# Attention scores in whole blocks of four PSUM banks in place of units of three, and a feed-forward layer in quarter steps

## The chip, the cores and the metric

The kernel runs on the 8 NeuronCores of one Trainium2 chip. Each core computes 512 of the 4 x 1024 rows of the output, and reads the 1024 rows of its sequence for that. The metric is the device time of the slowest core, in microseconds; the time before is the median of 3 runs.

## What is computed

A pre-norm transformer layer in fp32. There are 16 heads of 8 channels; queries and keys are the normed rows themselves, scaled per channel, and the values are the normed rows.

```python
def attn(x, rotation, entangle):                 # x: [4, 1024, 128]
    x = x.reshape(B, T, 16, 8).transpose(0, 2, 1, 3)
    q, k, v = x * rotation[None, :, None, :], x * entangle[None, :, None, :], x
    w = softmax(einsum('bhid,bhjd->bhij', q, k) / sqrt(8), axis=-1)
    return einsum('bhij,bhjd->bhid', w, v).transpose(0, 2, 1, 3).reshape(B, T, 128)

def ffn(x, fast_b, w_fc, w_proj, u, v, gate):     # bitlinear: x @ (ternary weights * row scale).T
    h = bitlinear(x, w_fc) + gate * (x @ v.T @ fast_b.T @ u.T)
    r = maximum(h, 0.0)
    return bitlinear(r * r, w_proj)

x = x + attn(layernorm(x), rotation, entangle)
x = x + ffn(layernorm(x), fast_b, w_fc, w_proj, u, v, gate)
```

## The kernel before, in words

**Tiling.** The 16 heads are four groups of four (HEADS). A score pass multiplies, for the four heads of a group, 32 rows of keys by the core's queries; the heads sit in the four row groups of TensorE, and each head's 128 x 512 scores fill one PSUM bank. ScalarE makes E = exp(scores) from PSUM to SBUF (L480). A value product (`pv`, L608 to L627) multiplies E by the values and a column of ones, four heads in the four column groups of TensorE, and adds up over the 8 key tiles in one bank (`o_bank`, bank 7). Bank 6 is `aux_ps`, in which everything else is made in turn: transposes, low-rank products, the first half's FFN.

**Outputs and results.** Group 0 and group 1 are computed for all 512 queries, groups 2 and 3 for 256 at a time (OUTPUTS, six in all). Two outputs share `o_bank` and make one result (RESULTS, three). When a result is complete, VectorE copies it out (`evacuate`, L994), TensorE transposes it (`transpose_output`, L638), and VectorE divides by the sums and adds it to the rows (`add_attention`). The next result's first `pv` waits for that copy (`s_ev`).

**First ring.** Group 0's 8 key tiles go through a ring of seven banks, 0 to 6, four banks a tile; exps are of one to three banks, as they lie side by side. TensorE issues some `pv` pieces (half of 512 queries each) behind each tile, by the table BEHIND_TILE.

**Units.** Groups 1 to 3 are 24 blocks of four banks (BLOCKS): 8 of one key tile with 512 queries, then 16 of two key tiles with 256. Their 96 banks are taken in order as 32 units of three (UNITS), in a ring of six banks, two units. `score(u)` (L589 to L606) writes a unit, whatever block its banks belong to, and one exp reads it; the last unit's exp is in two, by columns. E has 21 slots.

**The order on TensorE** is written out by hand (L733 to L744):

```python
for u in range(len(UNITS)):
    pe.wait_ge(s_E, FIRST_EXPS[TILES] + u + 1)
    if u + BUFFERS < len(UNITS):
        score(u + BUFFERS)
    first_values(BEHIND_UNIT.get(u, 0))
    other_work(u)
    for b in DONE_BY[u]:
        ...
            pv(G, jt)
```

So behind the exp of unit u come the scores two units on, then rest pieces of group 0, then other work by the tables LOW_RANK_AT, OUT_AT, W_AT, FFN_T_AT and FFN_H_AT (numbers are units): four low-rank steps (`low_rank_step`, L646 to L652), transposes of results (L638) and of weights (L663), the FFN transposes (L670), the FFN's first layer in two halves (`hidden_half`, L674), and then `pv` of the blocks whose last bank is in unit u. ScalarE works through the list EXPS and waits only for scores (`s_S`).

**VectorE** works in program order too (L1072 to L1086): `low_rank_factors` (two copies, then the two halves of the low-rank product, L1028), `evacuate(0)`, `add_attention(0)`, `centre_weights`, two weight copies, `evacuate(1)`, `add_attention(1)`, the FFN's statistics, `hidden_relu` for two halves (L1060, L1062), `evacuate(2)`, and the tail.

Of the kernel before, what the change touches and what calls it, by code (L numbers as in the profile page):

```python
# [21 lines left out]
TILES = T // P  # L22
# [11 lines left out]
PAIRS = (H - HG) // 2  # L34
GP = HG // 2
HALF = 512
UNIT_BANKS = 3
BUFFERS = 2

# [34 lines left out]
def width_of(G):  # L74
    return P * len(OUTPUTS[G][1])
# [16 lines left out]
def first_slots(jt):  # L92
    return [(HG * jt + h) % E_BANKS for h in range(HG)]


def first_runs(jt):

    banks, runs = first_banks(jt), [[0], [1]]
    for h in range(2, HG):
        if banks[h] == banks[h - 1] + 1:  # L100
            runs[-1].append(h)
        else:
            runs.append([h])
    return runs
# [5 lines left out]
SEQUENCE = [(b, h) for b in range(len(BLOCKS)) for h in range(HG)]  # L110
UNITS = [range(at, at + UNIT_BANKS) for at in range(0, len(SEQUENCE), UNIT_BANKS)]
LAST_UNIT = len(UNITS) - 1
SEQUENCE_BANK, SEQUENCE_SLOT = 3, 12


def bank_of(s):
    return (SEQUENCE_BANK + s) % RING


def slot_of(s):  # L120
    return (SEQUENCE_SLOT + s) % E_BANKS

DONE_BY = {u: [b for b in range(len(BLOCKS)) if (HG * b + HG - 1) // UNIT_BANKS == u] for u in range(len(UNITS))}


EXPS = [(first_banks(jt)[run[0]], len(run), first_slots(jt)[run[0]], slice(0, HALF), jt + 1) for jt in range(TILES) for run in first_runs(jt)]
# [19 lines left out]
BEHIND_FIRST_UNIT, BEHIND_RING = 1, 2  # L150
BEHIND_UNIT = {0: 2, 2: 1}
W_AT = [16, 20]
FFN_T_AT = 25
FFN_H_AT = [27, 29]
WARM_UP = [12, 2, 1, 2]


def build(nc, x_in, rot, ent, fast_b, w_fc, w_proj, u_in, v_in, gate, out):
    with ExitStack() as ctx:
# [8 lines left out]
        def bank(i):  # L168
            return psum[:, HALF * i:HALF * (i + 1)]
# [329 lines left out]
        def _(pe):  # L499
# [89 lines left out]
            def score(u):  # L589
                places = [(s, *SEQUENCE[s]) for s in UNITS[u]]  # L590
                for _, b, h in places:
                    G, tiles = BLOCKS[b]
                    g, _ = OUTPUTS[G]
                    if h == 0 and tiles[0] == 0:
                        pe.wait_ge(s_moved[g - 1], 16 * 2 * GP)
                for i in range(QN):
                    for s, b, h in places:
                        G, tiles = BLOCKS[b]
                        if i == len(tiles):
                            continue  # L600
                        g, q = OUTPUTS[G]
                        width, rows, jt = width_of(G), slice(QUAD_ROWS * h, QUAD_ROWS * (h + 1)), tiles[i]
                        last = nc.tensor.matmul(bank(bank_of(s))[:, width * i:width * (i + 1)],  # L603
                                                KT[rows, g - 1, P * jt:P * (jt + 1)], QT[rows, g - 1, P * q[0]:P * q[0] + width],
                                                start=True, stop=True, tile_position=(QUAD_ROWS * h, 0))
                last.then_inc(s_S, 1)  # L606
# [66 lines left out]
            def hidden(f, c, ps):  # L673
                return nc.tensor.matmul(ps, W1[:, P * c:P * (c + 1)], fT[:, f, :], start=True, stop=True)  # L674
# [1 line left out]
            def project(f, t, c, ps):  # L676
                return nc.tensor.matmul(ps, relu2[:, f, c, P * t:P * (t + 1)], W2[:, c, :], start=c == 0, stop=c == HC - 1)  # L677

            def hidden_half(i, ps):
                pe.wait_ge(s_fTc, 1)  # L680
                for j in range(HC // 2):
                    last = hidden(0, HC // 2 * i + j, ps[:, QW * j:QW * (j + 1)])
                last.then_inc(s_fc, 1)

            def other_work(n):
                if n in LOW_RANK_AT:
                    low_rank_step(LOW_RANK_AT.index(n))
                if n in OUT_AT:
                    r = OUT_AT.index(n)
                    pe.wait_ge(s_ev, r + 1)  # L690
                    take_aux((s_att, r + 1))
                    transpose_output(r, aux_ps)
                if n in W_AT:
                    transpose_weights(W_AT.index(n))
                if n == FFN_T_AT:
                    take_aux((s_fTc, 1))
                    ffn_transpose(0, ffn_ps)
                if n in FFN_H_AT:
                    i = FFN_H_AT.index(n)
                    take_aux((s_relu, 1 + i))  # L700
                    hidden_half(i, aux_ps)
# [24 lines left out]
            pe.wait_ge(s_E, FIRST_EXPS[TILES - 1])
            score(0)
            first_values(BEHIND_FIRST_UNIT)
            pe.wait_ge(s_E, FIRST_EXPS[TILES])
            score(1)  # L730
            first_values(BEHIND_RING)

            for u in range(len(UNITS)):  # L733
                pe.wait_ge(s_E, FIRST_EXPS[TILES] + u + 1)
                if u + BUFFERS < len(UNITS):
                    score(u + BUFFERS)
                first_values(BEHIND_UNIT.get(u, 0))
                other_work(u)
                for b in DONE_BY[u]:
                    G, tiles = BLOCKS[b]  # L740
                    for i, jt in enumerate(tiles):
                        if u == LAST_UNIT:
                            pe.wait_ge(s_E, FIRST_EXPS[TILES] + u + 1 + i)
# [382 lines left out]
```

## Time and profile before

| | |
|---|---|
| median of 3 runs | 87.04 us (86.84 to 87.11) |
| profiled execution | 86.97 us |
| its span on the slowest core (core 3) | 85.3 us (other cores 84.6 to 85.2) |
| TensorE busy | 75.8 us (89%) |
| ScalarE busy | 68.7 us (81%), of which exps of three banks in the units 49.9 |
| VectorE busy | 39.7 us (47%) |
| GpSimd busy | 19.8 us (23%) |
| chain that ended last | TensorE 73% of the span (`pv`, L622: 34%; scores, L603: 14%), ScalarE 7%, VectorE 7% |

The chain follows the program back from its last instruction, at each step to what released it. Up to 13 us the rows are loaded, normed and transposed; the first ring runs to about 28 us, the units to 75.6 us; the rest is the second half's FFN and the output. Times of the rows are from the start of the span. The profiler writes TensorE's fp32 product as two instructions, so 8 products are 16; the ends of pipelined products are modelled, so the start of the next row tells more than the duration.

### The profile page before, as it was taken

The page shows a single profiled execution, that of the slowest core. Times are in us where ns is not written, and L with a number is a line of the kernel's source. Part 1 is how long each engine was busy: PE and PEld are TensorE (multiplying, and loading weights), DVE is VectorE, ACT ScalarE, POOL GpSimd, SP SyncE. Part 2 cuts the span into 40 slices and gives each one's busy share as a digit, 9 for nine tenths or more (in the row PEclk, how much of TensorE's full clock was granted, in tenths as well). Part 3 has the DMA queues.
Part 4 walks back from the last instruction along what each step waited for, and adds up shares of the span by engine and source line. Part 5 has one row for each costly group of instructions (what it writes and reads, how often), then busy time and mean ns, then how long its engine had stood idle before and what let it go on. Part 6 is the DMA issues. An engine that isn't in the chain of part 4 may idle for free.

```text
span 85.3 us, 1891 instructions; the slowest of 8 cores (84.6 to 85.3 us)
## 1 busy us (share of the span) xinstructions
PE 75.8 (89%) x782; PEld 35.5 (42%) x782; DVE 39.7 (47%) x116; ACT 68.7 (81%) x67; POOL 19.8 (23%) x40
## 2 busy tenths in 40 slices
PE   2977768599999999999989799999999999999960
PEld 1324312223233343232443355554555556567950
DVE  4888999999910000031030269510315606629650
ACT  1968608999999999999998899999998997901620
POOL 5567030082899991000000000000000000000030
PEclk9999999999999999999999999999999999999999
DMA  0948200288896975000000000000000000000004
GB/s 2 210 70 163 76 0 12 27 96 171 137 146 151 141 179 79 0 0 0 4 8 0 0 0 0 8 0 0 0 8 0 0 0 0 8 0 0 0 0 123
DMA packets 3803, 3.87 MB, mean 45 GB/s; under 512 B 1472, under 2 KB 2896, under 8 KB 3792
## 3 DMA queue, kind: packets, MB, share of 16 engines
q1 hardware_dynamic: 3360, 3.39, 21.7%
q10 hardware_dynamic: 432, 0.33, 1.9%
q8 instruction: 8, 0.13, 0.6%
q14 instruction: 3, 0.02, 0.1%
HBM read 1.09 MB, written 0.26 MB: 16 GB/s over the span
## 4 chain that ended last, share of the span: by engine, by line
PE 73%; ACT 7%; DVE 7%; DMA 5%; issue 3%; POOL 2%; SPq 0%; DVEq 0%; ACTq 0%
PE psum L622 34%; PE psum L603 14%; PE psum L544 9%; ACT E L480 7%; PE psum L674 5%; DMA X<-in_x 5%; PE psum L677 3%; POOL rstd L414 2%; PE psum L638 2%; PE psum L663 1%; DVE o_sb L994 1%; PE psum L652 1%; PE psum L670 1%; DVE XT L880 1%; DVE XN L820 1%
## 5 line engine op out<-in xcount | busy, mean ns | idle before, releaser
L480 ACT ACTIVATE E<-psum 128x1536 f32<-128x1536 f32 (+3 forms) x49 | 57.4, 1269 | 2.1 <-PE psum L603 1.7
L622 PE MATMUL psum<-E,V 128*32 128x256 f32 (+1 forms) x440 | 34.0, 421 | 0.6 <-DVE o_sb L994 0.5
L622 PEld LDWEIGHTS psum<-E,V 128*32 128x32 f32 x440 | 11.2, 109 | 14.1 <-issue 6.1
L603 PE MATMUL psum<-QT,KT 32*128 32x256 f32 (+1 forms) x160 | 15.7, 360 | 0.1
L603 PEld LDWEIGHTS psum<-QT,KT 32*128 32x128 f32 x160 | 8.4, 182 | 14.6 <-ACT E L480 8.4
L450 POOL TENSOR_TENSOR y<-projected,X 128x256 f32<-128x256 f32 x1 | 0.7, 721 | 49.3 <-ACT projected L492 49.3
L544 PE MATMUL psum<-Q_with_shift,K 32*128 32x512 f32 x56 | 8.0, 640 | 1.5 <-ACT E L480 1.2
L503 PE MATMUL psum<-warm 128*128 128x512 bf16 x17 | 5.9, 493 | 1.5 <-DVE warm L790 1.5
L1022 DVE COPY uT<-psum 16x512 f32<-16x512 f32 x1 | 0.7, 679 | 13.9 <-PE psum L646 13.9
L480 ACT ACTIVATE E<-psum,shift_all 128x512 f32<-128x512 f32 (+1 forms) x2 | 2.1, 1112 | 3.2 <-PE psum L709 3.2
L544 PEld LDWEIGHTS psum<-Q_with_shift,K 32*128 32x128 f32 x56 | 2.2, 182 | 5.4 <-ACT E L480 4.9
L677 PE MATMUL psum<-W,relu 128*128 128x128 f32 x32 | 4.3, 278 | 0.0
L674 PE MATMUL psum<-fT,W 128*128 128x256 f32 x16 | 4.3, 398 | 0.0
L677 PEld LDWEIGHTS psum<-W,relu 128*128 128x128 f32 x32 | 4.0, 191 | 0.5 <-issue 0.4
L1055 DVE COPY W<-psum 128x512 f32<-128x512 f32 x2 | 1.4, 692 | 5.6 <-PE psum L663 5.6
L428 POOL COPY V<-XN 128x128 f32<-128x128 f32 (+1 forms) x6 | 2.0, 378 | 8.5 <-DVE QS L922 4.7
L503 PEld LDWEIGHTS psum<-warm 128*128 128x128 bf16 x17 | 2.0, 124 | 4.0 <-issue 2.2
L994 DVE COPY o_sb<-psum 128x256 f32<-128x256 f32 (+1 forms) x3 | 1.5, 514 | 4.1 <-PE psum L622 4.1
L445 POOL TENSOR_TENSOR w_above<-w_above,w_below 128x512 f32<-128x512 f32 x2 | 2.9, 1470 | 1.7 <-DVE w_below L986 1.7
L484 ACT COPY fT<-psum 128x256 f32<-128x256 f32 x1 | 0.4, 372 | 3.6 <-PE psum L670 3.6
L414 POOL TENSOR_TENSOR rstd<-var,neg_half 128x2 f32<-128x2 f32 x4 | 2.8, 701 | 1.7 <-DVE var L809 1.7
L1060 DVE TENSOR_SCALAR relu<-psum 128x512 f32<-128x512 f32 x2 | 1.4, 692 | 3.7 <-PE psum L674 3.7
(113 smaller groups left out, 77.9 us busy)
## 6 DMA issues: line engine op xcount, KB each, us to landing
KT<-KS SPq DMA_DIRECT2D x6, 256.0 KB, 4.8
QT<-QS SPq DMA_DIRECT2D x6, 128.0 KB, 4.9
X<-in_x SPq DMA_DIRECT2D x2, 128.0 KB, 3.4
X<-in_x ACTq DMA_DIRECT2D x2, 128.0 KB, 3.6
w_fc<-in_L_ffn_w_fc SPq DMA_DIRECT2D x1, 256.0 KB, 4.2
w_proj<-in_L_ffn_w_proj SPq DMA_DIRECT2D x1, 256.0 KB, 4.6
out<-y SPq DMA_DIRECT2D x1, 128.0 KB, 1.8
out<-y SPq DMA_DIRECT2D x1, 64.0 KB, 1.7
```

Of the source, the lines that this page charges most:

```text
L414: nc.gpsimd.tensor_tensor(out=rstd[:, tiles], in0=var[:, tiles], in1=neg_half[:, 0:STEP], op=ALU.pow).then_inc(s_rstd, 1)
L428: last = nc.gpsimd.tensor_copy(V[:, :, HG * g:HG * (g + 1), :][:, :, slots, at:at + D], channels)
L445: nc.gpsimd.tensor_tensor(out=o, in0=x, in1=z, op=op).then_inc(s_step, 1)
L480: nc.scalar.activation(E[:, at:at + banks, columns], scores[:, :, columns], ACT.Exp, bias=shift_all[:, 0:1] if n < UNSHIFTED else 0.0).the ...
L503: nc.tensor.matmul(ps, warm[:, 0:P], warm[:, :], start=True, stop=True)
L544: last = nc.tensor.matmul(bank(at), K0[rows, P * jt:P * (jt + 1)], queries[rows, :], start=True, stop=True, tile_position=(QUAD_ROWS * h, 0))
L603: last = nc.tensor.matmul(bank(bank_of(s))[:, width * i:width * (i + 1)], KT[rows, g - 1, P * jt:P * (jt + 1)], QT[rows, g - 1, P * q[0]:P ...
L622: last = nc.tensor.matmul(o_bank[VW * h:VW * (h + 1), columns], V[:, jt, HG * g + h, :], E[:, at, width * i + of_unit.start:width * i + of ...
L638: last = nc.tensor.transpose(ps[:, P * t:P * (t + 1)], o_sb[r % 2][:, P * t:P * (t + 1)], ident[:, :])
L674: return nc.tensor.matmul(ps, W1[:, P * c:P * (c + 1)], fT[:, f, :], start=True, stop=True)
L677: return nc.tensor.matmul(ps, relu2[:, f, c, P * t:P * (t + 1)], W2[:, c, :], start=c == 0, stop=c == HC - 1)
L994: nc.vector.tensor_copy(o_sb[r % 2][:, 0:width], o_bank[:, P * tiles[0]:P * tiles[0] + width]).then_inc(s_ev, 1)
```

## The change

Scores are made by whole blocks. Block 0 takes four banks of the first ring's seven as a ninth tile would; blocks 1 to 23 go through six banks, four at a time. Each block has two exps of two banks (block 0 one of one bank and one of three), the last block four, by columns. TensorE's loop runs over 24 blocks in place of 32 units: behind the first exp of block b come the scores of block b + 1, then pieces of the first values (now with blocks 0 to 2 of group 1 in halves, too), the other work, and the `pv` of block b - 1. The FFN's first layer for the first half comes in four steps of one chunk. E has 20 slots. The numbers in OUT_AT, W_AT, FFN_T_AT and FFN_H_AT are set anew; those in LOW_RANK_AT stay, and now count blocks. VectorE's program is unchanged.

```diff
-FIRST_RING, FIRST_AT, RING = 7, 6, UNIT_BANKS * BUFFERS
-E_BANKS = 21
+FIRST_RING, FIRST_AT, RING = 7, 6, 6
+E_BANKS = 20
...
+def block_banks(b):
+    if b == 0:
+        return first_banks(TILES)
+    return [(HG * (b - 1) + h) % RING for h in range(HG)]
...
-EXPS += [(bank_of(unit[0]), UNIT_BANKS, slot_of(unit[0]), columns, TILES + u + 1) for u, unit in enumerate(UNITS)
-         for columns in ([slice(0, HALF)] if u < LAST_UNIT else [slice(0, QW), slice(QW, HALF)])]
+EXPS += [(block_banks(b)[h], 2, block_slots(b)[h], columns, TILES + b + 1) for b in range(1, len(BLOCKS))
+         for columns in ([slice(0, HALF)] if b < LAST_BLOCK else [slice(0, QW), slice(QW, HALF)]) for h in (0, 2)]
...
-OUT_AT = [12, 23]
+OUT_AT = [10, 17]
 LOW_RANK_AT = [4, 6, 8, 9]
...
-BEHIND_FIRST_UNIT, BEHIND_RING = 1, 2
-BEHIND_UNIT = {0: 2, 2: 1}
-W_AT = [16, 20]
-FFN_T_AT = 25
-FFN_H_AT = [27, 29]
+BEHIND_BLOCK = [2, 2, 2, 3, 3]
+W_AT = [13, 15]
+FFN_T_AT = 18
+FFN_H_AT = [19, 20, 21, 22]
...
-            def hidden_half(i, ps):
+            def hidden_chunk(c):
+
+                if c % 2 == 0:
+                    take_aux((s_relu, 1 + c // 2))
                 pe.wait_ge(s_fTc, 1)
-                for j in range(HC // 2):
-                    last = hidden(0, HC // 2 * i + j, ps[:, QW * j:QW * (j + 1)])
-                last.then_inc(s_fc, 1)
+                last = hidden(0, c, aux_ps[:, QW * (c % 2):QW * (c % 2 + 1)])
+                if c % 2 == 1:
+                    last.then_inc(s_fc, 1)
...
-            pe.wait_ge(s_E, FIRST_EXPS[TILES - 1])
+            pe.wait_ge(s_E, FIRST_EXPS[TILES - 1] + 1)
             score(0)
-            first_values(BEHIND_FIRST_UNIT)
-            pe.wait_ge(s_E, FIRST_EXPS[TILES])
-            score(1)
-            first_values(BEHIND_RING)
-
-            for u in range(len(UNITS)):
-                pe.wait_ge(s_E, FIRST_EXPS[TILES] + u + 1)
-                if u + BUFFERS < len(UNITS):
-                    score(u + BUFFERS)
...
+            first_values(BEHIND_BLOCK[0])
+
+            for b in range(len(BLOCKS)):
+
+                pe.wait_ge(s_E, exps_of_blocks(b) + 1)
+                if b < LAST_BLOCK:
+                    score(b + 1)
+                if b + 1 < len(BEHIND_BLOCK):
+                    first_values(BEHIND_BLOCK[b + 1])
+                other_work(b)
+                if b > PIECES_OF_BLOCKS:
+                    G, tiles = BLOCKS[b - 1]
+                    pe.wait_ge(s_E, exps_of_blocks(b))
+                    for jt in tiles:
                         pv(G, jt)
+            G, tiles = BLOCKS[LAST_BLOCK]
+            for i, jt in enumerate(tiles):
+                pe.wait_ge(s_E, exps_of_blocks(LAST_BLOCK) + 2 * (i + 1))
+                pv(G, jt)
```

**TensorE around the end of the first result.** Before, from the third low-rank step (L652, the first half of the low-rank product) on; L603 are scores, L622 values (`pv`), L638 the transposes of the first result:

```order
L652 MATMUL psum<-fast_b_v,uT 128x128 x2
L603 MATMUL psum<-QT,KT 128x256 x6
L652 MATMUL psum<-fast_b_v,uT 128x128 x2
L622 MATMUL psum<-E,V 32x512 x4
L603 MATMUL psum<-QT,KT 128x256 x6
L622 MATMUL psum<-E,V 32x512 x4
L603 MATMUL psum<-QT,KT 128x256 x6
L622 MATMUL psum<-E,V 32x256 x8
L603 MATMUL psum<-QT,KT 128x256 x6
L638 MATMUL psum<-ident,o_sb 128x128 x4
```

The same place in the changed kernel; L649 is the low-rank product, L600 scores, L619 values, L635 the transposes:

```order
L649 MATMUL psum<-fast_b_v,uT 128x128 x2
L619 MATMUL psum<-E,V 32x512 x4
L600 MATMUL psum<-QT,KT 128x256 x8
L649 MATMUL psum<-fast_b_v,uT 128x128 x2
L619 MATMUL psum<-E,V 32x256 x8
L600 MATMUL psum<-QT,KT 128x256 x8
L635 MATMUL psum<-ident,o_sb 128x128 x4
```

The last values of the first result (32x512 x4) stood the work of two units behind the second half of the low-rank product; now they stand ahead of it, and the first values of group 2 (32x256 x8) right behind it.

**VectorE at that place**, the same before and after: the two low-rank copies that wait for a product, the copies of its two halves, the evacuation (L994, which waits for `s_pv`) and the start of `add_attention(0)`.

```order
L1022 COPY uT<-psum 16x512 [waits s_low_rank_product]
L1025 TENSOR_SCALAR fast_b_v<-psum,gate_c 16x128 [waits s_low_rank_product,s_low_rank_weights_loaded]
L1028 COPY low_rank<-psum 128x256 [waits s_low_rank_product] x2
L994 COPY o_sb<-psum 128x512 [waits s_pv]
L1004 RECIPROCAL rden<-psum 128x16x2 [waits s_o_transposed]
```

Nothing moved here; the evacuation stands behind the copy of the second half.

**TensorE at the end of the stage.** Before, with the FFN's first layer (L674) in two halves:

```order
L674 MATMUL psum<-fT,W 128x256 x2
L622 MATMUL psum<-E,V 32x256 x8
L603 MATMUL psum<-QT,KT 128x256 x12
L674 MATMUL psum<-fT,W 128x256 x2
L622 MATMUL psum<-E,V 32x256 x24
```

In the changed kernel (L671 is the FFN's first layer):

```order
L671 MATMUL psum<-fT,W 128x256
L619 MATMUL psum<-E,V 32x256 x8
L600 MATMUL psum<-QT,KT 128x256 x8
L671 MATMUL psum<-fT,W 128x256
L619 MATMUL psum<-E,V 32x256 x8
L600 MATMUL psum<-QT,KT 128x256 x8
L671 MATMUL psum<-fT,W 128x256
L619 MATMUL psum<-E,V 32x256 x8
L600 MATMUL psum<-QT,KT 128x256 x8
L671 MATMUL psum<-fT,W 128x256
L619 MATMUL psum<-E,V 32x256 x24
```

One chunk stands in each of the last four iterations that make scores, where two stood in two.

## Rows read from the trace of the kernel before

**Rows 1.** Stretches of the long middle stage: us, busy time of each engine, PEclk
```profile
core 3: us, PE busy (x) PEld busy (x) DVE busy (x) ACT busy (x) POOL busy (x), PEclk, DMA share, GB/s
27.80:46.60 18.80, 18.41 (x176) 6.51 (x172) 1.87 (x4) 18.44 (x14) 4.36 (x4) 1.00 0.25 46
46.60:75.60 29.00, 28.42 (x398) 15.59 (x394) 12.03 (x30) 26.59 (x21) 0.00 (x0) 1.00 0.01 2
```

**Rows 2.** Timeline of TensorE: start, duration, line, out<-in, instructions
```profile
19.74 1.14 PE L544 MATMUL psum<-Q_with_shift,K 32*128 32x512 f32 x8
...
28.94 0.51 PE L603 MATMUL psum<-QT,KT 32*128 32x512 f32 x3
29.38 1.07 PE L622 MATMUL psum<-E,V 128*32 128x256 f32 x16
30.38 0.51 PE L603 MATMUL psum<-QT,KT 32*128 32x512 f32 x3
```

**Rows 3.** Timeline of ScalarE's exps, short windows; shape is the first one's
```profile
19.09 0.60 ACT L480 ACTIVATE E<-psum 128x512 f32<-128x512 f32 x1
...
23.02 1.09 ACT L480 ACTIVATE E<-psum 128x512 f32<-128x512 f32 x2
23.51 1.51 ACT L480 ACTIVATE E<-psum 128x512 f32<-128x512 f32 x2
23.99 1.52 ACT L480 ACTIVATE E<-psum 128x1024 f32<-128x1024 f32 x2
...
26.95 1.94 ACT L480 ACTIVATE E<-psum 128x512 f32<-128x512 f32 x2
...
49.15 16.23 ACT L480 ACTIVATE E<-psum 128x1536 f32<-128x1536 f32 x12 [0.53 <-PE psum L603]
```

**Rows 4.** Timeline of all engines around the end of the first result
```profile
43.56 0.71 PE L652 MATMUL psum<-fast_b_v,uT 16*128 16x128 f32 x4 [0.34 <-DVE low_rank L1028]
44.20 1.06 PE L622 MATMUL psum<-E,V 128*32 128x512 f32 x8
44.31 0.42 DVE L1028 COPY low_rank<-psum 128x256 f32<-128x256 f32 x1 [0.80 <-PE psum L652]
45.20 0.50 PE L603 MATMUL psum<-QT,KT 32*128 32x256 f32 x6
...
45.75 1.45 ACT L480 ACTIVATE E<-psum 128x1536 f32<-128x1536 f32 x1 [0.30 <-PE psum L603]
46.63 0.51 PE L603 MATMUL psum<-QT,KT 32*128 32x256 f32 x6
46.76 0.69 DVE L994 COPY o_sb<-psum 128x512 f32<-128x512 f32 x1 [2.03 <-PE psum L622]
47.60 1.07 PE L622 MATMUL psum<-E,V 128*32 128x256 f32 x16 [0.47 <-DVE o_sb L994]
...
49.04 0.66 PE L638 MATMUL psum<-ident,o_sb 128*128 128x128 f32 x4
49.62 0.50 PE L603 MATMUL psum<-QT,KT 32*128 32x256 f32 x6
...
50.78 0.69 DVE L1018 TENSOR_TENSOR centred<-centred,att 128x512 f32<-128x512 f32 x1
51.39 0.68 DVE L1018 TENSOR_TENSOR X<-X,att 128x512 f32<-128x512 f32 x1
```

**Rows 5.** Timeline of TensorE at the end of the stage
```profile
69.11 1.13 PE L674 MATMUL psum<-fT,W 128*128 128x256 f32 x4
70.17 1.07 PE L622 MATMUL psum<-E,V 128*32 128x256 f32 x16
71.17 0.73 PE L603 MATMUL psum<-QT,KT 32*128 32x256 f32 x12
71.83 1.13 PE L674 MATMUL psum<-fT,W 128*128 128x256 f32 x4
72.89 2.80 PE L622 MATMUL psum<-E,V 128*32 128x256 f32 x48
75.62 0.71 PE L677 MATMUL psum<-W,relu 128*128 128x128 f32 x4
```

More of the change, by code:

```diff
@@ L36 @@
 HALF = 512
-UNIT_BANKS = 3
-BUFFERS = 2
 PLACES_OF_CHANNEL = 4
@@ L109 @@
           for jt in range(0, TILES, OWN // width_of(G))]
[L110 to L125, printed above, removed]
@@ L128, with block_slots @@
-EXPS = [(first_banks(jt)[run[0]], len(run), first_slots(jt)[run[0]], slice(0, HALF), jt + 1) for jt in range(TILES) for run in first_runs(jt)]
+LAST_BLOCK = len(BLOCKS) - 1
+def block_banks(b):
+    if b == 0:
+        return first_banks(TILES)
+    return [(HG * (b - 1) + h) % RING for h in range(HG)]
+def block_slots(b):
+    return first_slots(TILES + b)
+EXPS = [(first_banks(jt)[run[0]], len(run), first_slots(jt)[run[0]], slice(0, HALF), jt + 1)
+        for jt in range(TILES + 1) for run in first_runs(jt)]
@@ L135, with exps_of_blocks @@
+def exps_of_blocks(b):
+    return FIRST_EXPS[TILES] + (0 if b == 0 else len(first_runs(TILES)) + 2 * (b - 1))
 PLACES = {(0, jt, h): (first_slots(jt)[h], 0) for jt in range(TILES) for h in range(HG)}
-PLACES.update({(G, jt, h): (slot_of(HG * b + h), i) for b, (G, tiles) in enumerate(BLOCKS)
+PLACES.update({(G, jt, h): (block_slots(b)[h], i) for b, (G, tiles) in enumerate(BLOCKS)
                for i, jt in enumerate(tiles) for h in range(HG)})
 UNSHIFTED = len(first_runs(0))
-OUT_AT = [12, 23]
+OUT_AT = [10, 17]
@@ L144 @@
 LOW_RANK_AT = [4, 6, 8, 9]
-PIECES = [(0, None)] + [(jt, half) for jt in range(1, TILES) for half in range(QN)]
+PIECES_OF_BLOCKS = 3
+PIECES = [(0, 0, None)] + [(0, jt, half) for jt in range(1, TILES) for half in range(QN)]
+PIECES += [(1, b, half) for b in range(PIECES_OF_BLOCKS) for half in range(QN)]
 BEHIND_TILE = [0, 1, 1, 2, 1, 2, 2]
-BEHIND_FIRST_UNIT, BEHIND_RING = 1, 2
-BEHIND_UNIT = {0: 2, 2: 1}
-W_AT = [16, 20]
-FFN_T_AT = 25
-FFN_H_AT = [27, 29]
+BEHIND_BLOCK = [2, 2, 2, 3, 3]
+W_AT = [13, 15]
@@ L587, in maxima, with score @@
                     made(last)
[L589 to L603, printed above, removed]
+            def score(b):
+                G, tiles = BLOCKS[b]
+                g, q = OUTPUTS[G]
+                width = width_of(G)
+                if tiles[0] == 0:
+                    pe.wait_ge(s_moved[g - 1], 16 * 2 * GP)
+                for i, jt in enumerate(tiles):
+                    for h in range(HG):
+                        rows = slice(QUAD_ROWS * h, QUAD_ROWS * (h + 1))
+                        last = nc.tensor.matmul(bank(block_banks(b)[h])[:, width * i:width * (i + 1)],
                                                 KT[rows, g - 1, P * jt:P * (jt + 1)], QT[rows, g - 1, P * q[0]:P * q[0] + width],
@@ L631, in first_values @@
                 for _ in range(count):
-                    jt, half = next(pieces)
-                    pe.wait_ge(s_E, FIRST_EXPS[jt + 1])
-                    pv(0, jt, half)
+                    G, jt, half = next(pieces)
+                    pe.wait_ge(s_E, FIRST_EXPS[jt + 1] if G == 0 else exps_of_blocks(jt + 1))
+                    pv(G, jt, half)
             def transpose_output(r, ps):
@@ L698, in other_work @@
                 if n in FFN_H_AT:
[L699 to L701 removed]
+                    hidden_chunk(FFN_H_AT.index(n))
             pe.wait_ge(s_flag, 1)
@@ L723, in _ @@
                 first_values(BEHIND_TILE[jt])
[L726 removed]
+            pe.wait_ge(s_E, FIRST_EXPS[TILES - 1] + 1)
             score(0)
[L728 to L743 removed]
+            first_values(BEHIND_BLOCK[0])
[10 more added lines that the diff above has]
+                    for jt in tiles:
                         pv(G, jt)
+            G, tiles = BLOCKS[LAST_BLOCK]
+            for i, jt in enumerate(tiles):
+                pe.wait_ge(s_E, exps_of_blocks(LAST_BLOCK) + 2 * (i + 1))
+                pv(G, jt)
             pe.wait_ge(s_relu2, 2)
```

## The prediction

> **What bounds the kernel now.** I read the stretches first, then TensorE and ScalarE in order of time through the long middle stage. From the first group-1 scores (27.80) to the last attention output (75.60) TensorE is busy 18.41 + 28.42 = 46.83 of 47.80 us, at a granted clock of 1.00, and ScalarE 18.44 + 26.59 = 45.03 [rows 1]. Both look full, so the question is who waits for whom. A unit with nothing else in it is 0.44 us of scores (28.94 to 29.38) and 1.00 of values (29.38 to 30.38) on TensorE, 1.44 together [rows 2]. Twelve exps of three banks in a row take 16.23 us [rows 3], of which the first, that starts from rest, has 1.45 [rows 4]: (16.23 - 1.45) / 11 = 1.344 each. TensorE needs more per unit than ScalarE, and its other jobs (transposes, low-rank products, FFN) come on top. The reader should see in [rows 4] that TensorE's rows carry no idle time but 0.34 and 0.47, while ScalarE's row there has idle time that scores (L603) ended. TensorE sets the pace, ScalarE is close behind.
>
> **What the change takes from TensorE.** 96 banks of scores were 32 passes of three and become 24 passes of four. A four-wide pass is not shown as such. From below it is the three-wide pass, 0.435; from above 4/3 of it, 0.58. I take 0.435, since two units of three run back to back took 71.83 - 71.17 = 0.66, not 0.87: their row groups ran beside each other [rows 5]. That is 8 x 0.435 = 3.5 us less work on TensorE.
>
> **What it puts on ScalarE.** For two banks the ends of successive exps give 25.02 - 24.11 = 0.91, for one 25.51 - 25.02 = 0.49 [rows 3]; halfway between 1.344 and 0.49 is 0.917, which I use. A block of four banks then costs 2 x 0.917 = 1.834, where it was 4/3 x 1.344 = 1.792. Block 0 is one exp of one bank and one of three (1.83), the last block four of 2 x 256 columns (4 x 0.49). In all 1.83 + 44 x 0.917 + 1.96 = 44.1 us against 32 x 1.344 = 43.0: 1.1 more. The Trainium skill speaks harder against it: "ScalarE: Activation LUTs", What ACT_TABLE_LOAD costs, gives an ACTIVATE with immediate operands 186 ns and 0.833 ns an element, of which 93 ns overlap the next; a two-bank exp would then be an estimated 0.946, and the sum below would end near 88.7; the trace says 0.91 from end to end.
>
> **The new handshake.** Scores of block b+1 are issued when the first exp of block b has ended. TensorE sees that in 0.05 (an exp ends at 19.09 + 0.60 = 19.69 [rows 3], scores start at 19.74 [rows 2]), and ScalarE starts 0.55 after a pass starts (45.20 to 45.75 [rows 4]). An exp of two banks from rest is 1.45 - (1.344 - 0.917) = 1.02. So the first exp of b+1 can end 0.05 + 0.55 + 1.02 = 1.62 after that of b, where ScalarE alone needs 1.834: TensorE may be 0.21 late per block, and beyond that ScalarE stands. Before, two whole units lay in the ring.
>
> A light iteration is 0.435 + 1.00 = 1.435: there ScalarE leads, and TensorE waits 0.4. Three pieces instead of two (iterations 2 and 3) add 2 x 0.216 (a 256-column pass: (2.73 - 1.00) / 8 [rows 2, 5]) and give 1.87. An iteration with four transposes has 0.435 + 0.58 + 1.00 = 2.02 (49.04 to 49.62), one with a low-rank product 0.435 + 0.64 + 1.00 = 2.07 (43.56 to 44.20) [rows 4]. One such iteration alone fits in the 0.21 or misses it by 0.03.
>
> **In order of time.**
> 1. Blocks 0 to 8. The last first-ring exp ends at 26.95 + 1.94 = 28.89 [rows 3]; the order ahead of it is unchanged. Block 0's first exp ends at 29.38, block 1's at 29.38 + 1.344 + 0.917 = 31.64, block 8's at 31.64 + 7 x 1.834 = 44.48. Iteration 8 starts 0.05 later and takes 2.07: score(10) starts at 46.60, when the first output (groups 0 and 1) is complete. Before, that point is 46.63 [rows 4]: to here nothing is won, the 3.5 us are spent waiting for ScalarE.
> 2. Iteration 9. Values of group 2 need the first output evacuated. VectorE takes its work in order, and its evacuation stands behind the copy of the second low-rank half, whose product now runs only in this iteration, right ahead of those values. Before, it ran early enough. From [rows 4]: product to copy 44.31 - 43.56 = 0.75; copy 0.42; evacuation start to values 47.60 - 46.76 = 0.84; less 0.08 that two VectorE jobs overlap (50.78 + 0.69 against 51.39): 1.93. Product at 46.60 + 0.44 = 47.04, values at 48.97, score(11) at 49.97. TensorE stands 1.93 - 0.64 = 1.29, where it was 0.47; values had started at 47.60. ScalarE stands too: block 11's first exp ends at 49.97 + 1.57 = 51.54, against 50.0 unhindered.
> 3. Iterations 10 to 18. Iteration 10 (2.02) starts block 12's scores at 51.99, the exp ends at 53.56; from there ScalarE paces: 7 x 1.834 gives 66.40 for block 19. The weights' transposes, the second evacuation and the first FFN transposes cost nothing: light iterations stand around them, whose 0.4 is the cover; without it each adds its own 0.4 to 0.6.
> 4. Iterations 19 to 22 hold the FFN layer in quarters. A half was 1.06 (69.11 to 70.17 [rows 5]); a quarter is 1.06 - 2 x 0.216 = 0.63, if the switches before and after are paid per quarter, else 0.53. I take 0.63. Each iteration is 0.435 + 0.63 + 1.00 = 2.065, four in a row, over 1.834: TensorE sets the pace. Score(20) at 66.45, score(23) at 66.45 + 3 x 2.065 = 72.65; then 0.435 + 0.63 and the last three blocks of values, 2.73 (72.89 to 75.62 [rows 5]): 76.44. ScalarE's last exp ends at about 75.3, under these values.
> 5. Behind that, order and work are as before, from the row at 75.62 on [rows 5].
>
> **The sum.** 76.44 - 75.62 = +0.82. The profiled execution took 86.97 (span 85.3, the rest around it), so 87.79; the median shown, 87.04, is 0.07 above it. I forecast **87.8**.
>
> Unknowns: quarters at 0.53 take 0.4 off, exps at 0.91 another 0.2; a pass dearer by 0.02 adds 0.3 (some 16 of them lie on the path), an exp dearer by 0.01 another 0.3. My case's own range is 87.2 to 88.5.
>
> **Rivals.**
> - *The hold in iteration 9 doesn't bite* (14%). If the second low-rank copy were done before the output is complete, only 0.64 would lie between score(10) and the values, and all that follows would come 1.29 earlier: 87.79 - 1.29 = 86.5, faster, with the saved passes worth more than exps and quarters cost. It decides at a start of those values below 48.1. For it: VectorE had been idle for 2.03 before its evacuation [rows 4]. Against: its order and TensorE's are fixed, and the product can't start ahead of score(10).
> - *The hold stays at the present 0.47* (13%): 0.82 less, 87.0, no change.
> - *Passes or exps are dearer* (7%). A four-wide pass of 0.50 costs 16 x 0.065 = 1.0 more, 88.8; at 0.58 it is over 90. Exps dearer by 0.03 give 88.7. Against: the 0.66 for two units [rows 5], the ends in [rows 3].
> - *The clock drops* (3%). TensorE idled 0.97 of 47.80 us, all at clock 1.00 [rows 1]; by my steps it would stand for over 4, 1.29 in one piece. At 1.2 GHz a light iteration goes from 1.435 to at most 2.87, 1.0 over ScalarE's pace: 88.8 if for one iteration, 89.9 for two. Against: no row of this stage shows a lower clock. The Trainium skill, "TensorE: Matmul & The Clock Gate", Part 1, holds that activity releases the throttle and idleness brings it back; no row here shows the latter inside the stage.
>
> **How the numbers follow.** 0.3% (0.26 us) is about what a measurement of this kernel can tell from no change. My case has 63%: 62 slower, 1 the same. The present hold gives 12 to the same and 1 to faster; the hold that doesn't bite 14 to faster; dear passes and clock 10 to slower. So faster 0.15, same 0.13, slower 0.72. The range goes from 86.8, between the two better rivals, to 88.9, which takes in the first of the dear cases; left out are the 14% at 86.5 and a few beyond 89.
>
> **What would show it.** Four-wide passes with 0.43 to 0.44 to the values behind them. Two-bank exps 0.91 to 0.92 apart up to block 8, TensorE waiting for them. The evacuation of the first output right behind the low-rank copy, values of group 2 near 49.0, ScalarE idle some 1.5 there. Iterations of 2.07 between 66 and 73. Last values ending near 76.4. I am wrong if the first output is complete before 46.0, if values of group 2 start less than 1.6 after the product, or if what ScalarE stands idle sums to under 1.5.

## The result and the profile after

| | before | after |
|---|---|---|
| median of the runs beside each other | 87.08 us (86.84 to 87.24, 4 runs) | 88.89 us (88.23 to 89.26, 4 runs) |
| ratio (95% interval) | | 1.0202 (1.0137 to 1.0267): slower, by 1.4 to 2.7% |
| profiled execution, its span | 86.97, 85.3 on core 3 | 88.82, 87.1 on core 5 |
| middle stage, first group-1 scores to the end of the last values | 47.81 (47.80 to 47.82 on all cores) | 48.22 or 48.23 on cores 0, 3, 4, 7; 49.62 to 49.78 on cores 1, 2, 5, 6 |

The middle stage is the stretch that the prediction's sum covers (27.80 to 75.62 on core 3 before). What follows it takes 9.55 to 9.61 us over the cores, where it took 9.56 to 9.73. So the slowest core has changed by -0.06 in the start of its stage (27.75 for 27.81), +1.93 in the stage and -0.02 behind it (9.61 on core 5 for 9.63 on core 3): the 1.8 between the spans. The ratios given here and below leave out five executions that the record marks as slow, with cores of one or both dies at a lower clock: two of before_late_lr, two of halves, one of after_filled.

The cores of the changed kernel do not agree, and the view of the cores (span and mean granted TensorE clock) shows in what they differ:

```profile
core 0: 85.7 us, clock 1.000
core 1: 86.7 us, clock 0.980
core 2: 86.5 us, clock 0.980
core 3: 85.3 us, clock 0.996
core 4: 85.0 us, clock 1.000
core 5: 87.1 us, clock 0.980
core 6: 86.8 us, clock 0.980
core 7: 85.1 us, clock 0.996
```

The four cores at 0.980 are the four with the long stage. The view by stretches tells where in the stage they lose it. First core 4, whose clock held: up to the first result's completion, the iteration that holds the low-rank step, up to the next score pass, the iterations behind it, the rest.

```profile
core 4: us, PE busy (x) PEld busy (x) DVE busy (x) ACT busy (x) POOL busy (x), PEclk, DMA share, GB/s
27.20:45.78 18.58, 16.91 (x198) 6.36 (x195) 1.44 (x3) 18.58 (x21) 4.45 (x4) 1.00 0.28 50
45.78:48.93 3.15, 1.94 (x32) 1.25 (x28) 1.02 (x2) 2.66 (x3) 0.00 (x0) 1.00 0.00 0
48.93:53.40 4.47, 4.34 (x72) 2.44 (x72) 3.23 (x9) 3.82 (x5) 0.00 (x0) 1.00 0.00 0
53.40:75.40 22.00, 21.41 (x308) 10.80 (x297) 8.11 (x21) 20.60 (x25) 0.00 (x0) 1.00 0.01 2
```

And core 5, the slowest, cut at the same places, with the same columns:

```profile
27.75:46.34 18.59, 16.92 (x198) 6.36 (x194) 1.44 (x3) 18.59 (x21) 4.34 (x4) 1.00 0.25 47
46.34:49.49 3.15, 1.95 (x32) 1.25 (x28) 1.02 (x2) 2.66 (x3) 0.00 (x0) 1.00 0.00 0
49.49:53.96 4.47, 4.47 (x52) 2.32 (x52) 2.88 (x9) 2.31 (x3) 0.00 (x0) 0.62 0.00 0
53.96:77.50 23.54, 22.82 (x329) 11.48 (x321) 8.45 (x21) 22.11 (x26) 0.00 (x0) 1.00 0.01 2
```

In the first two rows TensorE, VectorE and ScalarE are alike on the two cores to 0.01 us. Then core 5 has a mean granted clock of 0.62 for 4.47 us, directly behind the iteration in which TensorE was busy 1.95 of 3.15 us, and gets 52 of TensorE's instructions done where core 4 gets 72. It ends the stage 49.74 - 48.22 = 1.52 later. In [rows 1] the clock was 1.00 throughout.

The timeline of core 4 shows the iteration itself, to be held against [rows 4] (here and below, rows of other engines and of weight loads that don't bear on the reading are left out):

```profile
43.91 0.51 PE L600 MATMUL psum<-QT,KT 32*128 32x256 f32 x8 [0.33 <-ACT E L482]
44.25 0.61 PE L649 MATMUL psum<-fast_b_v,uT 16*128 16x128 f32 x4
44.78 1.06 PE L619 MATMUL psum<-E,V 128*32 128x512 f32 x8
45.78 0.51 PE L600 MATMUL psum<-QT,KT 32*128 32x256 f32 x8
46.12 0.60 PE L649 MATMUL psum<-fast_b_v,uT 16*128 16x128 f32 x4
46.76 0.42 DVE L1028 COPY low_rank<-psum 128x256 f32<-128x256 f32 x1 [1.44 <-PE psum L649]
47.10 0.68 DVE L994 COPY o_sb<-psum 128x512 f32<-128x512 f32 x1
47.93 1.07 PE L619 MATMUL psum<-E,V 128*32 128x256 f32 x16 [1.21 <-DVE o_sb L994]
48.93 0.51 PE L600 MATMUL psum<-QT,KT 32*128 32x256 f32 x8
49.49 1.02 ACT L482 ACTIVATE E<-psum 128x1024 f32<-128x1024 f32 x1 [1.05 <-PE psum L600]
```

VectorE is free (it idles 1.44 ahead of its copy, and the first result is complete at 45.78), but the evacuation stands behind the copy of the second low-rank half, whose product has only just run. TensorE idles 1.21 for it, ScalarE 1.05; this wait is the hold of the text below. Where the clock falls, the same rows run on more slowly. Core 5 behind the hold:

```profile
48.49 1.07 PE L619 MATMUL psum<-E,V 128*32 128x256 f32 x16 [1.21 <-DVE o_sb L994]
49.49 0.51 PE L600 MATMUL psum<-QT,KT 32*128 32x256 f32 x8
49.93 1.00 PE L635 MATMUL psum<-ident,o_sb 128*128 128x128 f32 x4
50.87 1.94 PE L619 MATMUL psum<-E,V 128*32 128x256 f32 x16
```

Values take 1.94 there, 1.07 before the fall. On core 2 the fall comes while TensorE still stands: its hold goes from 46.88 to 48.09, and the clock is at the lower of its two levels (0.50) before any row behind it has run.

```profile
46.88:47.70 0.82, 0.00 (x1) 0.00 (x0) 0.78 (x2) 0.82 (x2) 0.00 (x0) 1.00 0.00 0
47.85:48.09 0.24, 0.00 (x1) 0.03 (x1) 0.09 (x1) 0.24 (x1) 0.00 (x0) 0.50 0.00 0
```

The hold is not TensorE's only idle piece. In iteration 2 it stands 0.76 for ScalarE (core 4), and no fall follows there on any core:

```profile
31.08 0.51 PE L600 MATMUL psum<-QT,KT 32*128 32x512 f32 x4 [0.76 <-ACT E L482]
```

### The profile page after: what moved, and what is told of

Its sections match the earlier page's. It is cut to its first block, busy times and chain, and to the rows that moved or that the text cites. A ratio compares the mean times of both kernels' runs of the same rounds, so it can differ in the third digit from the quotient of the medians.

```text
span 87.1 us, 1959 instructions; the slowest of 8 cores (85.0 to 87.1 us)
## 1 busy us (share of the span) xinstructions
PE 75.6 (87%) x806; PEld 34.9 (40%) x806; DVE 39.6 (45%) x116; ACT 69.4 (80%) x84; POOL 19.8 (23%) x40
## 4 chain that ended last, share of the span: by engine, by line
PE 44%; ACT 36%; DVE 6%; DMA 5%; POOL 2%; issue 2%; SPq 0%; DVEq 0%; ACTq 0%
ACT E L482 36%; PE psum L619 17%; PE psum L546 9%; PE psum L600 6%; PE psum L671 5%; DMA X<-in_x 5%; PE psum L674 3%; POOL rstd L416 2%; PE psum L635 2%; PE psum L649 1%; PE psum L667 1%; DVE XT L880 1%; DVE o_sb L994 1%; DVE XN L820 1%; PE psum L552 1%
## 5 line engine op out<-in xcount | busy, mean ns | idle before, releaser
L482 ACT ACTIVATE E<-psum 128x1024 f32<-128x1024 f32 (+2 forms) x66 | 58.0, 999 | 3.2 <-PE psum L600 2.6
L619 PE MATMUL psum<-E,V 128*32 128x256 f32 (+1 forms) x464 | 34.7, 416 | 1.2 <-DVE o_sb L994 1.2
L619 PEld LDWEIGHTS psum<-E,V 128*32 128x32 f32 x464 | 12.2, 110 | 16.1 <-issue 7.1
L600 PE MATMUL psum<-QT,KT 32*128 32x256 f32 (+1 forms) x160 | 12.5, 370 | 2.4 <-ACT E L482 1.7
L600 PEld LDWEIGHTS psum<-QT,KT 32*128 32x128 f32 x160 | 6.6, 188 | 15.5 <-ACT E L482 14.3
L505 PE MATMUL psum<-warm 128*128 128x512 bf16 x17 | 6.4, 523 | 1.5 <-DVE warm L790 1.5
L671 PE MATMUL psum<-fT,W 128*128 128x256 f32 x16 | 4.8, 412 | 0.0
L674 PE MATMUL psum<-W,relu 128*128 128x128 f32 x32 | 4.3, 278 | 0.0
L674 PEld LDWEIGHTS psum<-W,relu 128*128 128x128 f32 x32 | 4.0, 191 | 0.5 <-issue 0.4
L1028 DVE COPY low_rank<-psum 128x256 f32<-128x256 f32 x2 | 0.8, 424 | 4.8 <-PE psum L649 4.8
```

The lines of the kernel that those rows point to most:

```text
L482: nc.scalar.activation(E[:, at:at + banks, columns], scores[:, :, columns], ACT.Exp, bias=shift_all[:, 0:1] if n < UNSHIFTED else 0.0).the ...
L505: nc.tensor.matmul(ps, warm[:, 0:P], warm[:, :], start=True, stop=True)
L600: last = nc.tensor.matmul(bank(block_banks(b)[h])[:, width * i:width * (i + 1)], KT[rows, g - 1, P * jt:P * (jt + 1)], QT[rows, g - 1, P * ...
L619: last = nc.tensor.matmul(o_bank[VW * h:VW * (h + 1), columns], V[:, jt, HG * g + h, :], E[:, at, width * i + of_unit.start:width * i + of ...
```

## Experiments

The theory from this reading (H): the hold in that iteration is the cause, directly and through the clock behind it. Against it stood that the waits of the whole blocks (0.4 us an iteration by the forecast, 0.76 at most in one piece by the trace) bring the clock down (R), and that the FFN's quarter steps cost the time (Q). "Stage" is the middle stage as above; it is the finer measure, as it agrees to 0.02 to 0.05 us over the cores of an execution whose clock held. A core whose mean clock is under 0.985 is counted as one whose clock fell: 8 of the 32 core executions of the changed kernel, at least one core in each of its 4 executions; in all 42 executions of the kernel before beside the experiments 2 of 336.

**evac_first.** The changed kernel, with VectorE's evacuation of the first result ahead of the second low-rank half.

```diff
-                for i, part in enumerate(LOW_RANK_PARTS):
-                    dve.wait_ge(s_lt, 3 + i)
-                    nc.vector.tensor_copy(low_rank[:, part, :].rearrange("p t c -> p (t c)"),
-                                          aux_ps[:, C * part.start:C * part.stop]).then_inc(s_lr, 1)
+                low_rank_half(0)
+
+            def low_rank_half(i):
+                part = LOW_RANK_PARTS[i]
+                dve.wait_ge(s_lt, 3 + i)
+                nc.vector.tensor_copy(low_rank[:, part, :].rearrange("p t c -> p (t c)"),
+                                      aux_ps[:, C * part.start:C * part.stop]).then_inc(s_lr, 1)
...
             evacuate(0)
+            low_rank_half(1)
             add_attention(0)
```

> The changed kernel with one edit on VectorE: the first result is evacuated ahead of the copy of the second low-rank half, so the evacuation no longer stands behind a product that TensorE makes in iteration 9. Theory H (the hold of iteration 9 is the cause, directly and through the clock that falls behind it): TensorE's wait ahead of group 2's first values falls from 1.21 to about 0.1, the stage from the first group-1 scores to the last values from 48.2 to about 47.1 us, no core shows a granted clock under 0.99, and the time is 86.3 (85.9 to 86.7), faster than before. Rival R (whole blocks with their waits of about 0.4 us a block bring the clock down): the wait goes, but some cores still show 0.98 in each execution and the time is 87.5 to 88.2.

Measured: 86.43 us, ratio to before 0.9912 (0.9899 to 0.9925); stage 47.06; no core's clock fell in 5 executions. The timeline of its core 6 at the place:

```profile
46.38 0.69 DVE L994 COPY o_sb<-psum 128x512 f32<-128x512 f32 x1 [0.60 <-PE psum L619]
46.58 0.60 PE L649 MATMUL psum<-fast_b_v,uT 16*128 16x128 f32 x4
47.22 1.07 PE L619 MATMUL psum<-E,V 128*32 128x256 f32 x16
```

The evacuation runs beside the product, and the values start with no idle time ahead of them. Blocks, their waits (0.76 again in iteration 2) and quarters are all still there, and the kernel is faster than before by 0.9%: one wait decides the sign.

**lr_early.** The changed kernel with all low-rank steps earlier.

```diff
-LOW_RANK_AT = [4, 6, 8, 9]
+LOW_RANK_AT = [4, 5, 6, 7]
```

> The changed kernel with the four low-rank steps at iterations 4, 5, 6, 7 in place of 4, 6, 8, 9: the second half's copy is done before the first result is complete. H: TensorE's wait ahead of group 2's first values is about 0.5 (evacuation alone), the stage takes about 47.1 us as with the evacuation first, clock 0.99 or more on every core, time 86.3 (85.9 to 86.8). R: clock 0.98 on some cores, 87.5 to 88.2. If heavy iterations next to each other mattered by themselves, it would be 0.3 or more above the kernel with the evacuation first.

Measured: 86.16 us, 0.9873 (0.9859 to 0.9888); stage 46.88 to 46.91; no clock fell. TensorE still waits for the evacuation, but 0.26 where it was 1.21 (timeline, core 5):

```profile
46.43 0.69 DVE L994 COPY o_sb<-psum 128x512 f32<-128x512 f32 x1 [2.03 <-PE psum L619]
47.27 1.07 PE L619 MATMUL psum<-E,V 128*32 128x256 f32 x16 [0.26 <-DVE o_sb L994]
```

**before_late_lr.** The kernel before, with its last low-rank step moved to where the hold arises; no blocks and no quarters.

```diff
-LOW_RANK_AT = [4, 6, 8, 9]
+LOW_RANK_AT = [4, 6, 8, 11]
```

> The kernel before, in units of three, with its last low-rank step moved from unit 9 to unit 11, right ahead of group 2's first values: the hold of the changed kernel alone, without whole blocks. H: a wait of about 1.2 us there where 0.47 was, the 0.34 at the old place gone, so the stage is 0.4 to 0.6 longer on a core whose clock holds (87.5), and some cores show 0.98 or less behind it, which makes the slowest core 88.3 to 89.3. R: no clock falls, 87.4 to 87.7.

Measured: 88.62 us (88.05 to 89.5, 6 runs), 1.0164 (1.0123 to 1.0205). The clock fell on 19 of 48 core executions, at least one in each execution (12 of 32 in the four that the ratio counts). The cores of the profiled execution, and the stretch behind the hold on one core of each kind:

```profile
core 2: 87.8 us, clock 0.961
...
core 4: 84.8 us, clock 1.000
core 5: 86.5 us, clock 0.980
```

```profile
48.20:52.70 4.50, 4.50 (x68) 2.60 (x68) 3.27 (x9) 3.95 (x3) 0.00 (x0) 1.00 0.00 0
```

```profile
48.45:52.95 4.50, 4.50 (x46) 2.40 (x46) 2.90 (x9) 2.90 (x2) 0.00 (x0) 0.62 0.00 0
```

The first of these stretches is core 4's, the second core 5's, each from the score pass behind a hold of 1.20 us. Core 4's stage is 47.95, only 0.14 over the kernel before; core 5's is 49.44, and core 2's, where the low clock lasted longer, 50.91. So a hold that costs next to nothing by itself costs 1.5 us where the clock falls behind it, and the time is that of the slowest of eight cores. R is not needed: these are the old units. Nor does the sum of TensorE's idle time decide: in the stage of core 4 it is 1.37 us here and 2.33 in lr_early, where no clock fell.

**halves.** The changed kernel with the FFN's first layer in halves again, at blocks 19 and 21.

```diff
-FFN_H_AT = [19, 20, 21, 22]
+FFN_H_AT = [19, 21]
...
-hidden_chunk(FFN_H_AT.index(n))
+hidden_chunk(2 * FFN_H_AT.index(n))
+hidden_chunk(2 * FFN_H_AT.index(n) + 1)
```

> The changed kernel with the first FFN layer in two halves (iterations 19 and 21) in place of four quarters. H: the stage is about 0.2 us shorter (a half is 1.06, two quarters 1.26, and a light iteration stands between), the hold and the clock of 0.98 on some cores stay, time 88.3 to 88.9. Rival Q (the quarter steps are what costs): 0.8 us or more less, 88.0 or under, with the hold still there.

Measured: 88.71 us, 1.0184 (1.0167 to 1.02); stage 48.11 on the cores whose clock held, 0.11 less than with quarters (0.2 expected). The clock fell on 18 of 56 core executions (12 of 40 in the five that the ratio counts), at least one in each execution. Quarters cost 0.1; Q falls as the cause of the 1.8.

**before_lr_spread.** lr_early is faster than the kernel before by 1.0 us. Is that the whole blocks, or the low-rank step? The kernel before with the steps spread as far as its units allow without the wait:

```diff
-LOW_RANK_AT = [4, 6, 8, 9]
+LOW_RANK_AT = [4, 6, 7, 9]
```

> The kernel before, in units of three, with the third low-rank step at unit 7 in place of 8, so that TensorE no longer waits 0.34 us for the copy of the first half ahead of the fourth step. Theory W (whole blocks gain by themselves once the hold is gone: stage 46.9 us with early low-rank steps, 47.8 before): this edit regains 0.3 at most, stage 47.5, time 86.8 to 87.0. Rival L (the gain of the early low-rank steps has nothing to do with whole blocks): 86.0 to 86.4, as the changed kernel with the early steps.

Measured: 86.56 us, 0.9916 (0.9885 to 0.9947); stage 47.21, 0.60 under the kernel before (0.34 had been expected: the one idle piece that it takes away). The time lies between the two theories. By the stages about two thirds of lr_early's gain (0.60 of 0.93) is to be had without whole blocks, and 47.21 - 46.88 = 0.33 is what blocks in quarters are worth with all else of the change and with low-rank steps that do not stand at the same places. The values of group 2 wait 0.47 still (timeline, core 3), so the 0.60 was not that wait. It was won around the two low-rank products: from the score pass ahead of them to the one behind the values that follow took 4.53 before (40.67 to 45.20) and takes 3.94 here (40.54 to 44.48). The idle 0.34 is gone from there; no run tells where the other 0.25 went.

```profile
46.88 1.07 PE L622 MATMUL psum<-E,V 128*32 128x256 f32 x16 [0.47 <-DVE o_sb L994]
```

**lr_fill, lr_early_halves, lr_fill_halves.** The edits joined: LOW_RANK_AT = [4, 5, 6, 9] with evac_first's order; lr_early with halves; the first of these with halves. The notes behind # say which kernel has the line; they do not stand in the code.

```diff
-LOW_RANK_AT = [4, 6, 8, 9]
+LOW_RANK_AT = [4, 5, 6, 9]      # lr_fill, lr_fill_halves, with evac_first's edit
+LOW_RANK_AT = [4, 5, 6, 7]      # lr_early_halves
-FFN_H_AT = [19, 20, 21, 22]
+FFN_H_AT = [19, 21]             # both halves kernels, with the two lines of halves
```

> The changed kernel with low-rank steps at 4, 5, 6 and 9 and VectorE's evacuation ahead of the copy of the second half: the last product fills the time in which the evacuation runs. W: iteration 8 is light, the wait of 0.26 ahead of group 2's first values is filled, stage 46.8, clock 0.99 or more everywhere, time 86.0 to 86.2. Rival: no change against the early steps beyond 0.05, as ScalarE sets the pace there.

> The changed kernel with low-rank steps at 4, 5, 6, 7 and the first FFN layer in two halves at iterations 19 and 21. If quarter steps cost what their switches cost, the stage is 0.1 to 0.2 shorter than with the early steps alone (46.8), time 86.0 (85.9 to 86.1). Rival Q0 (quarters cost nothing, halves lose at ScalarE what they save at TensorE): 86.15 to 86.4.

> The three edits together: low-rank steps at 4, 5, 6 and 9, the evacuation ahead of the last copy, the FFN layer in halves at 19 and 21. If they add up: stage 46.65, time 85.9. If ScalarE sets the pace between them: 86.1.

Measured: 86.33 us, 0.9907 (0.9871 to 0.9943), stage 46.91 to 46.94; 86.05 us, 0.9862 (0.9833 to 0.989), stage 46.76 to 46.79; 86.22 us, 0.9865 (0.9833 to 0.9897), stage 46.79 to 46.82. Taking the last 0.26 of wait away gained nothing (46.91 against lr_early's 46.88), so lr_fill and lr_fill_halves missed the 46.8 and 46.65 that were expected. The timelines of core 3 fit the rival that ScalarE sets the pace: in both kernels its exps run without a break there (42.95 to 49.51 in lr_fill, 42.80 to 48.45 in lr_early), and in lr_fill TensorE waits 0.33 for an exp instead. The clock fell on 2 of lr_fill's 48 core executions, both in one, and on none of the other two kernels'. Halves are again worth about 0.12. lr_early_halves has the lowest median of the study; against lr_early's 86.16 its 86.05 is less than the runs scatter, and only the stage tells them apart.

**after_filled.** How much of the loss is the hold's length, and how much the clock? The changed kernel with its hold left in place, and TensorE given useless work inside it: three products of 512 columns into `aux_ps` once the second low-rank half has been copied. Nothing is left out.

```diff
 low_rank_step(LOW_RANK_AT.index(n))
+if n == LOW_RANK_AT[-1]:
+    pe.wait_ge(s_lr, 4)
+    warm_up(3, aux_ps)
```

> The changed kernel with three idle products of 512 columns added on TensorE inside the hold, behind the copy of the second low-rank half and ahead of group 2's first values, into the bank that is free then; VectorE's order and the hold's length stay. Theory C (standing still in one piece brings the clock down): TensorE's idle piece falls from 1.21 to about 0.6, the stage stays 48.2 to 48.4 us, no core shows a granted clock under 0.985, and the time is 87.4 to 87.7, so that 1.2 to 1.4 us of the loss go with the clock alone. Rival D (the clock follows from values and scores coming late, or from the waits per block): some cores still show 0.98 in each execution, 88.5 to 89.0.

Measured: 87.76 us, 1.0066 (1.0041 to 1.0091); nine of ten executions at 87.48 to 88.02, with no core's clock fallen. The tenth took 90.98, with cores 4 and 5 at a mean clock of 0.929, which theory C did not expect; where in it the clock fell is not known, as it was not profiled. In the profiled execution: stage 48.28 to 48.30 on all cores, lowest mean clock 0.997. The timeline of core 3 and the stretch behind:

```profile
47.19 0.60 PE L649 MATMUL psum<-fast_b_v,uT 16*128 16x128 f32 x4
47.83 0.42 DVE L1031 COPY low_rank<-psum 128x256 f32<-128x256 f32 x1 [1.45 <-PE psum L649]
48.31 0.82 PE L505 MATMUL psum<-warm 128*128 128x512 bf16 x3 [0.52 <-DVE low_rank L1031]
49.06 1.07 PE L619 MATMUL psum<-E,V 128*32 128x256 f32 x16
```

```profile
50.06:54.50 4.44, 4.31 (x72) 2.41 (x72) 3.21 (x9) 3.80 (x5) 0.00 (x0) 1.00 0.02 4
```

The values start 1.87 after the product, no earlier than without the filling (1.81), and the stage is 0.07 longer than the changed kernel's on a core whose clock held. Yet the time falls from 88.89 to 87.76, by 1.13. TensorE's idle piece is another, 0.52 (0.74 on cores 0 and 6) for 1.21, and the clock behind it 1.00 for 0.62 on the changed kernel's core 5.

**before_late_filled.** The same filling in before_late_lr.

> The kernel before with its last low-rank step right ahead of group 2's first values, and the same three idle products inside the hold. C: stage 47.9 to 48.1, clock 0.985 or more on every core, time 87.1 to 87.5, over 1 us less than without them. D: 88.3 to 89.0, clock 0.98 on some cores.

Measured: 87.38 us, 1.0018 (0.9997 to 1.004), 1.24 less than before_late_lr; stage 48.00 to 48.02, where before_late_lr had 47.95 and, with the clock fallen, 49.44 and 50.91. In the profiled execution core 6's clock fell at 8 us, ahead of the stage, and not behind the filled hold. In both kernels, then, the work that was late is as late as before, and with the clock's fall 1.13 and 1.24 us are gone.

One rival stands against the filling. Both filled kernels ran on another chip (10 on record) than before_late_lr and halves (2), the record does not say which chip the changed kernel's own four runs had, and no unfilled hold ran beside the filled ones. The kernel before took 87.15 us on chip 10, with the clock fallen on 1 of 168 core executions, and 87.19 and 87.22 on chip 2, with none of 88 and 1 of 80. So it is likely, but not shown, that the filling and not the chip kept the clock up. What does not hang on it: on one chip, side by side, the two kernels with the hold lost the clock in each execution and the two without it in none; core 2 above lost it while it stood; and within one execution the cores that lost it took 1.4 to 1.56 us longer than those that kept it.

## Why the prediction was right, and where it was wrong

The direction held. 88.89 lies 0.01 inside the upper edge of the range (88.9) and 1.1 above the forecast of 87.8, and outside the 87.2 to 88.5 that the prediction gave its own case. That edge had been set for dearer passes, which did not come; that the time lies inside it is luck. The steps, as us from the first group-1 scores, forecast (less 27.80) against core 4 (less 27.20):

| | forecast | core 4 |
|---|---|---|
| score(10) starts, first output complete | 18.80 | 18.58 |
| second low-rank product | 19.24 | 18.92 |
| values of group 2 | 21.17 | 20.73 |
| score(11) | 22.17 | 21.73 |
| score(20) | 38.65 | 38.23 |
| end of the last values | 48.64 | 48.22 |

1. *Passes and exps: right.* The four-wide pass takes 0.44, the value that the three-wide pass had. Two-bank exps are 0.917 apart, worked out from two rows of ScalarE's timeline on core 4:

```profile
37.20 2.99 ACT L482 ACTIVATE E<-psum 128x1024 f32<-128x1024 f32 x3
...
38.12 10.32 ACT L482 ACTIVATE E<-psum 128x1024 f32<-128x1024 f32 x11
```

The first row's last exp ends at 40.19 and is the second of the other row's eleven, whose last ends at 48.44: 8.25 / 9. The Trainium skill's price for it ("ScalarE: Activation LUTs", What ACT_TABLE_LOAD costs) gave the estimate 0.946; the measurement is 0.917, and decides.

2. *Blocks 0 to 8: next to nothing won, nearly right.* From the first group-1 scores to the first result's completion it is 18.58 us where it was 18.83 (27.80 to 46.63), 0.25 won for the 0.03 forecast. ScalarE is busy 18.58 of 18.58 us there. The chain that ended last, on the page of the profile, shows ScalarE's part for the whole span (core 5): TensorE had 73% and ScalarE 7% of it before.

```profile
PE 44%; ACT 36%; DVE 6%; DMA 5%; POOL 2%; issue 2%; SPq 0%; DVEq 0%; ACTq 0%
```

3. *The hold in iteration 9: right in mechanism, its terms somewhat too long.* A low-rank product behind a score pass costs less than the terms: iteration 8 is 45.78 - 43.91 = 1.87 (0.34 + 0.53 + 1.00), where 2.07 was summed, and iteration 9's pass has 0.34 to the product for 0.44. Product to values is 1.81, not 1.93. Iteration 8's 0.2 makes the first result complete early; with 0.1 + 0.12 behind it, that is the 0.4 by which all later rows of the table are early. The mark "ScalarE idle some 1.5" fell: it is 1.05 there, since the score pass came 0.44 sooner. In all it is 1.1 by the view of the waits on core 4, under the 1.5 at which the prediction called itself wrong; on core 5, where the clock fell, it is 2.6. So on the cores that kept their clock this sign spoke against the size of the hold, though the hold was there.

4. *Iterations 10 to 22: right.* The table's last rows keep their distance of 0.42 to 0.44. An iteration with a quarter is 2.06 on core 4 (0.43 + 0.63 + 1.00; forecast 2.065):

```profile
65.43 0.51 PE L600 MATMUL psum<-QT,KT 32*128 32x256 f32 x8
65.86 0.70 PE L671 MATMUL psum<-fT,W 128*128 128x256 f32 x2
66.49 1.07 PE L619 MATMUL psum<-E,V 128*32 128x256 f32 x16
67.49 0.51 PE L600 MATMUL psum<-QT,KT 32*128 32x256 f32 x8
```

The claim that quarters pay the switches each time is borne out by halves, though at 0.11, not the 0.4 between the two prices; the iteration without FFN work that stands between the halves waits for ScalarE (1.64 us on core 3 of halves, 67.94 to 69.58, for 1.44 of work), so that the pair 19 and 20 takes 4.14 in halves and 4.13 in quarters (65.43 to 69.56 on core 4).

5. *The sum: +0.82 forecast, +0.41 where the clock held, +1.93 on the slowest core.* The 0.41 between the first two is that of item 3. Without the clock this kernel would have been near 86.97 + 0.41 = 87.4, an estimate from the stage; after_filled gave 87.76.

**The step that failed is "The clock drops (3%)".** The mechanism stood there, with a price (88.8 for one iteration) that the result came within 0.1 of, but with a chance that left it out of the forecast. That the price fits is luck as well: it was 87.8 + 1.0, and the runs had about 87.4 + 1.5, a sum 0.4 too high and a fall priced 0.5 too low; on core 5 the fall reaches over iteration 10 into the next. The reason given was that no row of the stage showed a lower clock though TensorE idled 0.97 of 47.80 us. Those were pieces of 0.47 and less [rows 4]; the prediction itself put 1.29 in one piece, which no row of this stage had, so the rows couldn't bear a chance as low as 3%. And nothing in the chance allowed for eight cores. Here the clock fell on 8 of 32 core executions, a quarter; had the cores been independent of each other, at least one of eight would have it in 1 - 0.75^8 = 90% of the executions (it was 4 of 4), and the metric takes that one. Of what was cited, "TensorE: Matmul & The Clock Gate", Part 1, of the Trainium skill, that idleness brings the throttle back, this trace now agrees: the granted clock is 1.00 ahead of the hold and 0.62 behind it on core 5, and 0.50 at the end of the hold on core 2.

Left open: why some cores fall and others don't with the same rows ahead of the hold, whether the filling kept the clock up where an unfilled hold would have lost it on the same chip, and where 0.25 of before_lr_spread's 0.60 went. No idle piece between 0.76 and 1.20 us was tried.

## What to carry to other kernels

When a step moves, look on the engine that works in order for whoever stands behind it: here an evacuation that was ready waited for a copy of other work, and two lines of VectorE's order were worth 2.5 us. A long idle piece of TensorE has two prices, its own length and a lower clock behind it, and where the time is that of the slowest of eight cores, a fall that hits a quarter to two fifths of the core executions is paid almost every time (here in all 17 executions of the three kernels with such a piece); take the piece away, or try to fill it. And before work is saved on an engine, see whether it will still set the pace: eight score passes fewer moved the pace to ScalarE, and with the wait removed whole blocks were worth about 0.33 us of the 3.5 saved.

## What the runs showed of the hardware

- A single idle piece of 1.2 us brought the granted clock down to the lower of its two levels on some cores: 0.50 on core 2 of the changed kernel while TensorE still stood, 0.62 on average over the next 4.5 us on core 5. It cost 1.4 to 1.56 us on each profiled core that fell (in one execution 2.96), and came on 8 of 32, 19 of 48 and 18 of 56 core executions of three kernels. Of the kernels with blocks whose longest piece in the stage was 0.76 us (evac_first, lr_early, lr_fill and the two with halves) 2 of 216 core executions fell, of the kernel before, with 0.47, 2 of 336; not all falls need lie in the stage, as one of before_late_filled's came at 8 us. It was the same with units and with blocks.
- A score pass in four row groups takes no longer than one in three (0.44 us to the values behind it in both). The low-rank product, of 16 rows, starts 0.34 behind a score pass, where a value product in column groups starts 0.44 behind it.
